# GpSimd's z work moved to other steps of the second pass, and one VectorE operation fewer in the first

## The chip, the core and the metric

The kernel runs on one core of a Trainium2 chip. The core has a matrix engine (PE, TensorE), a vector engine (DVE, VectorE), an activation engine (ACT, ScalarE), a general one (POOL, GpSimd), and queues that issue transfers (SP among them). The metric is the device time of one execution in microseconds, lower is better.

## The reference

The input x is one image of 512 x 512 pixels with 128 channels. Layer norms are taken over the channels of a pixel, `_ln` over the 16 channels of z.

```python
xn = _ln_c(x)                                        # 512 x 512 pixels, 128 channels
a = sigmoid((xn @ Wa1 + ba1) * (xn @ Wa2 + ba2))     # 16 channels
b = sigmoid((xn @ Wb1 + bb1) * (xn @ Wb2 + bb2))
g = sigmoid(xn @ Wg + bg)
z = einsum('bikc,bkjc->bijc', a, b)                  # 16 channels, 512 x 512
x = x + g * (_ln(z, ln2_g, ln2_b) @ Wz + bz)
...
t = x as 262144 tokens
t = t + ffn(_ln_t(t))   # 64 experts; softmax over the tokens, each expert takes its 8 best tokens
```

## The kernel before

Pixels are worked on in 256 groups of 128 x 8 pixels (8 tiles of 128 pixels x 128 channels). There are two passes and a short tail.

**First pass** (`body1`, lines 405 and following on each engine). Groups are loaded, VectorE takes the statistics of their tiles (`bn_stats`, line 875), and for every pair of groups it works out mean and inverse root in a chain of small operations on 128 x 16 numbers (`norm_op`, 14 of them, numbered 0 to 13), which are placed one by one between the statistics of the even step. The last one, number 13 (line 848), makes minus mean times root, stands at the head of the odd step, and signals `norm_ready`. GpSimd waits for that and normalises seven of the eight tiles of each group as x * root + shift (line 524); VectorE does the eighth (line 919). TensorE transposes the tiles and multiplies them with the weights, ScalarE applies the sigmoids, and the gates and a are written out; b stays on the chip.

**Second pass** (`body2`). One step handles one group n; u is its place in a row of 8 steps (`U2`). The 256 groups are 8 slabs of 32 groups, 4 rows each. z of the next slab is made while the present one is used, one of its 16 channels every second step. The order on each engine is written out by hand:

- VectorE in every step: multiplies the two halves of h with the gate (lines 1014 and 1022), which lets GpSimd add x (signals `gated_low` and `gated`), takes the eight largest logits of an earlier group and their places (lines 1030 and 1045), and takes the statistics of the eight tiles (line 1035), the first four after GpSimd's first half (`y_low`), the other four after the second (`y_ready`). In odd steps it also scales the logits of one group (line 1054, after the place search). In even steps it runs the chain of the pair (`root2_op`, helper lines 807 to 830; operations 0 and 1 near the head of the step, 2 to 10 between the statistics, 11 in the odd step) and takes one channel of z out of PSUM (`take_z`, lines 935 and 939). All operations of the chain read and write SBUF alone; the statistics have one input; the others named here read PSUM.
- GpSimd in every step: adds x to both halves (lines 590 and 592, 128 x 512 each). In steps 1 and 5 of the row it adds two channels of z to the running sum and the sum of squares (`add_step`, lines 548 and 551, four instructions). In steps 3 and 7 it normalises one batch of z of four groups (`make_zn`, lines 568 and 572), two batches ahead.
- TensorE in every step: transposes of the group before, logits, and h of the next group once `gated` is signalled (line 1368); in even steps a channel of z (line 1355), in steps 1 and 5 the transposes of the normalised batch of z (line 1361).
- VectorE at the end of a slab (row 3): the 12 operations of `zfin_op` on 128 x 256 numbers turn the sums into mean and root of the next slab, six in step 2 and six in step 3, placed between the statistics.

Of the kernel before, what the change touches and what calls it, by code (L numbers as in the profile page):

```python
# [41 lines left out]
CH1 = 13  # L42
# [10 lines left out]
def build(nc, x, Wa1, ba1, Wa2, ba2, Wb1, bb1, Wb2, bb2, ln2_g, ln2_b, Wg, bg, Wz, bz,  # L53
# [32 lines left out]
    with ctx:  # L86
# [284 lines left out]
        def zn_step(r, h, rr, u):  # L371


            if rr is None:
                return h, (r - h * (GS // U2)) * (U2 // ZB) + u // ZB + 2
            batch = (r * U2 + u) // ZB + 2
            return (batch // (GS // ZB), batch % (GS // ZB)) if batch < NG // ZB else None
# [119 lines left out]
        def _(pool):  # L497
# [17 lines left out]
            def body1(r):  # L515
                for u in range(U1):
# [6 lines left out]
                    for t in range(GT - 1):  # L523
                        norm = G.tensor_scalar(x_in[:, s, t], x_in[:, s, t], norm1[:, par, 0, i + t:i + t + 1],  # L524
                                               norm1[:, par, 1, i + t:i + t + 1], ALU.mult, ALU.add)
                        if t == HT - 1:
                            norm.then_inc(xn_low, 1)
# [52 lines left out]
            make_zn(0, 1, 1)  # L580

            def body2(r, h, rr):
                for u in range(U2):
# [9 lines left out]
                    for back in (3, 1) if u % ZB == 1 else ():  # L593
# [3 lines left out]
                    batch = zn_step(r, h, rr, u) if u % ZB == 3 and valid(n) else None  # L597
                    if batch:
                        make_zn(*batch, r * (U2 // ZB) + u // ZB + 2)
# [179 lines left out]
        def _(dve):  # L779
# [53 lines left out]
            def norm_op(i, par, base):  # L833
# [7 lines left out]
                elif i == 3:  # L841
                    V.scalar_tensor_tensor(mean, tmp1[:, 0], 0.5, st[:, :, 4], ALU.mult, ALU.add).then_inc(chain1, 1)
                elif i == 4:
                    spread_op(3, st, tmp1, EPS_C, 2).then_inc(chain1, 1)
                elif i < 13:
                    root_op(i - 5, tmp1[:, 1], y, tmp1[:, 3], tmp1[:, 2]).then_inc(chain1, 1)
                else:
                    V.scalar_tensor_tensor(mean, mean, -1.0, y, ALU.mult, ALU.mult).then_inc(norm_ready, 1)  # L848

            def body1(r):  # L850
                for u in range(U1):
# [33 lines left out]
                    else:  # L885
                        chain(13)
# [30 lines left out]
                    if valid(m):  # L917
                        dve.wait_ge(norm_ready, (r * (U1 // 2) + v // 2) + 1)
                        V.tensor_scalar(x_in[:, v % NX1, GT - 1], x_in[:, v % NX1, GT - 1],
                                        norm1[:, v // 2 % 2, 0, v % 2 * GT + GT - 1:v % 2 * GT + GT],  # L920
                                        norm1[:, v // 2 % 2, 1, v % 2 * GT + GT - 1:v % 2 * GT + GT],
                                        ALU.mult, ALU.add).then_inc(xn_own, 1)
# [60 lines left out]
            def body2(r, h, rr):  # L983
                for u in range(U2):
# [54 lines left out]
                    if bn:  # L1039
                        dve.wait_ge(y_low, n + 1)  # L1040
                    stats(0)
                    if valid(m):
                        dve.wait_ge(max_done, m + 1)
                        dve.sem_inc(dve_gate, 1)
                        V.max_index(out=place[:, b, s], in_max=cand[:, b, s, 0:K], in_values=psum[:, 6, :]).then_inc(cand_done, 1)  # L1045
# [10 lines left out]
                    if u == 2:  # L1056
                        finish(0)
                    if u == 3:
                        finish(6)
                    chain(2)  # L1060
                    if u == 2:
                        finish(1)
                    stats(1)
                    chain(3)
                    if u == 3:
                        finish(7)
                    stats(2)
                    chain(4)
                    if u == 2:
                        finish(2)  # L1070
                    if u == 3:
                        finish(8)
                    stats(3)
                    chain(5)
                    if u == 3:
                        finish(9)
                    if bn:
                        dve.wait_ge(y_ready, n + 1)
                    stats(4)
                    chain(6)  # L1080
                    if u == 2:
                        finish(3)
                    if u == 3:
                        finish(10)
                    stats(5)
                    chain(7)
                    if u == 2:
                        finish(4)
                    stats(6)
# [423 lines left out]
```

## Time and profile before

| what | value |
|---|---|
| median of 3 runs | 2846.76 us (2839.78 to 2856.62) |
| profiled execution, its own time | 2845.97 us |
| its span, first to last instruction | 2844.3 us |
| first pass | to about 1060 us of the span |
| second pass, first to last step of VectorE | 1143.3 to 2697.4 us |
| PE, DVE, ACT, POOL busy | 88%, 85%, 56%, 64% of the span |
| granted TensorE clock, mean | 0.951 |

"Busy" is the time in which an engine had an instruction in execution. An instruction that is held up after its start counts as busy. The releaser behind an idle time ("<-") is the instruction after whose end the waiting one could go on.

### The profile page before, as it was taken

The page shows a single profiled execution, that of the slowest core. Times are in us where ns is not written, and L with a number is a line of the kernel's source. Part 1 is how long each engine was busy: PE and PEld are TensorE (multiplying, and loading weights), DVE is VectorE, ACT ScalarE, POOL GpSimd, SP SyncE. Part 2 cuts the span into 40 slices and gives each one's busy share as a digit, 9 for nine tenths or more (in the row PEclk, how much of TensorE's full clock was granted, in tenths as well). Part 3 has the DMA queues.
Part 4 walks back from the last instruction along what each step waited for, and adds up shares of the span by engine and source line. Part 5 has one row for each costly group of instructions (what it writes and reads, how often), then busy time and mean ns, then how long its engine had stood idle before and what let it go on. Part 6 is the DMA issues. An engine that isn't in the chain of part 4 may idle for free. (4 is left out here: it accounts for less than half of the span.)

```text
span 2844.3 us, 74908 instructions
## 1 busy us (share of the span) xinstructions
PE 2492.0 (88%) x16595; PEld 2052.9 (72%) x16595; DVE 2419.6 (85%) x9699; ACT 1600.7 (56%) x4096; POOL 1833.7 (64%) x2714
## 2 busy tenths in 40 slices
PE   6999999999999985999999889999899999988816
PEld 5888888888888874677777667777676777766614
DVE  7999999999989971899999899998898899998941
ACT  4877777877777771454554445544444445444410
POOL 5988888888878863665665566655655656554520
PEclk9999999999999998999999999999999999999958
DMA  6888888888888864788887878878878878889916
GB/s 204 279 281 277 275 279 274 273 273 275 280 280 272 282 226 136 269 296 273 290 289 270 277 270 290 291 267 278 269 274 284 276 271 288 280 323 338 334 32 241
DMA packets 276026, 763.60 MB, mean 268 GB/s; under 512 B 45234, under 2 KB 78452, under 8 KB 275572
## 3 DMA queue, kind: packets, MB, share of 16 engines
q1 hardware_dynamic: 246988, 740.20, 77.1%
q10 hardware_dynamic: 28200, 19.35, 2.3%
q8 instruction: 104, 1.70, 0.2%
q14 instruction: 222, 1.82, 0.2%
q0 software_dynamic: 512, 0.53, 0.1%
HBM read 472.00 MB, written 287.97 MB: 267 GB/s over the span
## 5 line engine op out<-in xcount | busy, mean ns | idle before, releaser
L524 POOL TENSOR_SCALAR arena<-arena 128x128 f32<-128x128 f32 x1792 | 855.4, 492 | 194.2 <-DVE arena L848 194.2
L1326 PE MATMUL psum<-w_all,arena 128*128 128x192 f32 x4096 | 921.8, 330 | 0.1
L590 POOL TENSOR_TENSOR arena<-arena 128x512 f32<-128x512 f32 x256 | 326.1, 1274 | 571.0 <-DVE arena L1014 381.4
L1326 PEld LDWEIGHTS psum<-w_all,arena 128*128 128x128 f32 x4096 | 636.8, 196 | 40.8 <-ACT arena L672 0.3
L1323 PE MATMUL psum<-ident,arena 128*128 128x128 f32 x2048 | 573.0, 280 | 67.9 <-ACT arena L672 41.7
L1035 DVE BATCH_NORM_STATS2 arena<-arena 128x6 f32<-128x128 f32 x2048 | 518.3, 283 | 67.7 <-POOL arena L590 65.2
L743 ACT ACTIVATE arena<-psum 128x1024 f32<-128x1024 f32 x256 | 267.0, 1043 | 441.7 <-PE psum L1407 432.3
L875 DVE BATCH_NORM_STATS2 arena<-arena 128x6 f32<-128x128 f32 x2048 | 508.0, 279 | 5.7 <-issue 3.8
L1407 PE MATMUL psum<-w_exp,arena 128*128 128x64 f32 x4096 | 494.1, 275 | 0.0
L1407 PEld LDWEIGHTS psum<-w_exp,arena 128*128 128x128 f32 x4096 | 487.1, 195 | 0.0
L1368 PE MATMUL psum<-arena 64*128 64x512 f32 x1024 | 304.7, 673 | 113.7 <-DVE arena L1022 111.5
L663 ACT ACTIVATE arena<-psum 128x512 f32<-128x512 f32 x512 | 306.6, 599 | 137.7 <-PE psum L1326 129.2
L1323 PEld LDWEIGHTS psum<-ident,arena 128*128 128x128 f32 x2048 | 290.9, 142 | 123.4 <-issue 79.9
L1392 PEld LDWEIGHTS psum<-ident,arena 128*128 128x128 f32 x2048 | 241.2, 146 | 129.2 <-POOL arena L590 39.5
L592 POOL TENSOR_TENSOR arena<-arena 128x512 f32<-128x512 f32 x256 | 324.4, 1267 | 0.0
L1392 PE MATMUL psum<-ident,arena 128*128 128x128 f32 x2048 | 297.7, 286 | 29.7 <-ACT arena L743 14.2
L672 ACT ACTIVATE arena<-psum 128x512 f32<-128x512 f32 x512 | 308.2, 602 | 10.2 <-PE psum L1323 10.2
L1355 PEld LDWEIGHTS psum<-b_flat,arena 128*128 128x128 f32 x1024 | 196.0, 201 | 148.6 <-issue 110.3
L1355 PE MATMUL psum<-b_flat,arena 128*128 (+1 forms) x1024 | 270.5, 411 | 32.4 <-DMA arena<-aT_dram 28.9
L752 ACT ACTIVATE psum<-psum,arena 128x512 f32<-128x512 f32 x256 | 169.5, 662 | 187.2 <-DVE arena L1045 177.1
L736 ACT ACTIVATE arena<-psum,arena 128x64 f32<-128x64 f32 x1024 | 223.7, 329 | 66.8 <-issue 25.3
L667 ACT ACTIVATE arena<-psum 128x256 f32<-128x256 f32 x512 | 197.0, 385 | 75.0 <-DVE arena L870 68.4
(187 smaller groups left out, 3239.3 us busy)
## 6 DMA issues: line engine op xcount, KB each, us to landing
arena<-in_x_dram SPq DMA_DIRECT2D x512, 512.0 KB, 5.1
gate_dram<-arena SPq DMA_DIRECT2D x256, 512.0 KB, 5.8
arena<-gate_dram SPq DMA_DIRECT2D x256, 512.0 KB, 5.7
out_dram<-arena SPq DMA_DIRECT2D x256, 512.0 KB, 3.2
arena<-aT_dram SPq DMA_DIRECT2D x128, 256.0 KB, 5.3
aT_dram<-arena SPq DMA_DIRECT2D x64, 256.0 KB, 2.8
b_flat<-in_L_ffn_weight_dram ACTq DMA_DIRECT2D x64, 256.0 KB, 5.6
b_flat<-in_L_ffn_weight_dram SPq DMA_DIRECT2D x32, 512.0 KB, 11.5
```

The costliest lines, as they stand in the source:

```text
L524: norm = G.tensor_scalar(x_in[:, s, t], x_in[:, s, t], norm1[:, par, 0, i + t:i + t + 1], norm1[:, par, 1, i + t:i + t + 1], ALU.mult, ALU ...
L590: G.tensor_tensor(yg[:, s, 0:HT], yg[:, s, 0:HT], xg[:, s, 0:HT], ALU.add).then_inc(y_low, 1)
L592: G.tensor_tensor(yg[:, s, HT:GT], yg[:, s, HT:GT], xg[:, s, HT:GT], ALU.add).then_inc(y_ready, 1)
L663: A.activation(g_out[:, v % 4, half * HT:(half + 1) * HT].rearrange("p (b t) c -> p b t c", b=2), banks[:, :, :, 4 * C:], ACT.Sigmoid).the ...
L672: A.activation(xT1[:, half], psum[:, half, :], ACT.Copy, bias=1.0).then_inc(xt_ready, 1)
L875: last = V.bn_stats(st1[:, u // 2 % 2, u % 2 * GT + t], x_in[:, u % NX1, t])
L1035: last = V.bn_stats(st2[:, u // 2 % 2, u % 2 * GT + t], yg[:, u % NX, t])
L1323: xt = PE.transpose(psum[:, half, t * P:(t + 1) * P], x_in[:, u % NX1, half * HT + t], ident[:, :])
L1326: pr = PE.matmul(psum[:, 2 + 2 * half + t // 2, at:at + 4 * C + CZ], xT1[:, half, t * P:(t + 1) * P], w_all[:, :], start=True, stop=True)
L1355: last = PE.matmul(psum[:, bank, 0:SLAB], at_in[:, slot, k], ba_all[:, k, c, z_cols(slab)], start=(k == 0), stop=(k == KB - 1))
L1392: last = PE.transpose(psum[:, 2 + t // HT, t % HT * P:(t % HT + 1) * P], yg[:, v % NX, t], ident[:, :])
L1407: last = PE.matmul(psum[:, 4 + v % 2, t * E:(t + 1) * E], yT[:, t * P:(t + 1) * P], w_exp[:, :], start=True, stop=True)
```

## The change

- First pass: operation 3 of the chain makes minus the mean, operation 13 is gone, and root's last operation (12) signals `norm_ready` itself. The tiles are normalised as (x + minus mean) * root, with the same instructions.
- Second pass, GpSimd: the sums of z move from steps 1 and 5 to steps 2 and 6, the normalisation of z from steps 3 and 7 to steps 0 and 4, and it is made one batch ahead instead of two. So the extra work of GpSimd falls into even steps. One batch that was made ahead of the pass is left out there.
- Second pass, VectorE: in odd steps the logits are scaled first, then the place search, then the wait for `y_low` and the first statistics. In even steps the order is as before. The 12 operations of `zfin_op` all go into step 3, seven between the statistics and five in a row at its end.

```diff
-CH1 = 13
+CH1 = 12
...
-                return h, (r - h * (GS // U2)) * (U2 // ZB) + u // ZB + 2
-            batch = (r * U2 + u) // ZB + 2
+                return h, (r - h * (GS // U2)) * (U2 // ZB) + u // ZB + 1
+            batch = (r * U2 + u) // ZB + 1
...
-                        norm = G.tensor_scalar(x_in[:, s, t], x_in[:, s, t], norm1[:, par, 0, i + t:i + t + 1],
-                                               norm1[:, par, 1, i + t:i + t + 1], ALU.mult, ALU.add)
+                        norm = G.tensor_scalar(x_in[:, s, t], x_in[:, s, t], norm1[:, par, 1, i + t:i + t + 1],
+                                               norm1[:, par, 0, i + t:i + t + 1], ALU.add, ALU.mult)
...
-            make_zn(0, 1, 1)
...
-                    for back in (3, 1) if u % ZB == 1 else ():
+                    for back in (4, 2) if u % ZB == 2 else ():
...
-                    batch = zn_step(r, h, rr, u) if u % ZB == 3 and valid(n) else None
+                    batch = zn_step(r, h, rr, u) if u % ZB == 0 and valid(n) else None
                     if batch:
-                        make_zn(*batch, r * (U2 // ZB) + u // ZB + 2)
+                        make_zn(*batch, r * (U2 // ZB) + u // ZB + 1)
...
-                    V.scalar_tensor_tensor(mean, tmp1[:, 0], 0.5, st[:, :, 4], ALU.mult, ALU.add).then_inc(chain1, 1)
+                    V.scalar_tensor_tensor(mean, tmp1[:, 0], -0.5, st[:, :, 4], ALU.mult, ALU.subtract).then_inc(chain1, 1)
...
-                elif i < 13:
-                    root_op(i - 5, tmp1[:, 1], y, tmp1[:, 3], tmp1[:, 2]).then_inc(chain1, 1)
                 else:
-                    V.scalar_tensor_tensor(mean, mean, -1.0, y, ALU.mult, ALU.mult).then_inc(norm_ready, 1)
+                    root_op(i - 5, tmp1[:, 1], y, tmp1[:, 3], tmp1[:, 2]).then_inc(chain1 if i < 12 else norm_ready, 1)
...
-                    else:
-                        chain(13)
...
-                    if bn:
+                    if bn and u % 2 == 0:
                         dve.wait_ge(y_low, n + 1)
-                    stats(0)
-                    if valid(m):
-                        dve.wait_ge(max_done, m + 1)
-                        dve.sem_inc(dve_gate, 1)
-                        V.max_index(out=place[:, b, s], in_max=cand[:, b, s, 0:K], in_values=psum[:, 6, :]).then_inc(cand_done, 1)
+                    if u % 2 == 0:
+                        stats(0)
...
+                    if valid(m):
+                        dve.wait_ge(max_done, m + 1)
+                        dve.sem_inc(dve_gate, 1)
+                        V.max_index(out=place[:, b, s], in_max=cand[:, b, s, 0:K], in_values=psum[:, 6, :]).then_inc(cand_done, 1)
+                    if bn and u % 2 == 1:
+                        dve.wait_ge(y_low, n + 1)
+                    if u % 2 == 1:
+                        stats(0)
+                    chain(2)
+                    stats(1)
+                    if u == 3:
                         finish(0)
...
+                    if u == 3:
+                        finish(7, 8, 9, 10, 11)
                     chain(10)
```

## Rows read from the trace of the kernel before

**Rows 1.** Busy time by stretch: both passes and the last slab.
```profile
core 0: us, PE busy (x) PEld busy (x) DVE busy (x) ACT busy (x) POOL busy (x), PEclk, DMA share, GB/s
100.00:1000.00 900.00, 848.09 (x5556) 763.43 (x5555) 819.28 (x3777) 708.48 (x1611) 742.42 (x1556) 0.98 0.86 277
1400.00:2400.00 1000.00, 911.10 (x5994) 711.91 (x5996) 909.75 (x3302) 489.72 (x1413) 602.16 (x562) 0.97 0.82 279
2600.00:2690.00 90.00, 73.90 (x485) 56.17 (x484) 79.89 (x293) 40.58 (x117) 44.32 (x36) 0.92 0.97 356
```
**Rows 2.** Waits, second pass (1130 to 2690 us): total us, times, longest us.
```profile
PE psum L1368 <- DVE arena L1022: 111.5, 147, 3.7
DVE arena L1035 <- POOL arena L590: 65.0, 179, 1.1
```
**Rows 3.** Timeline, VectorE, first pass: start us, us, engine, line, operation.
```profile
510.81 0.17 DVE L820 SCALAR_TENSOR_TENSOR arena<-arena 128x16 f32<-128x16 f32 x1
511.13 0.18 DVE L848 SCALAR_TENSOR_TENSOR arena<-arena 128x16 f32<-128x16 f32 x1
511.22 0.87 DVE L875 BATCH_NORM_STATS2 arena<-arena 128x6 f32<-128x128 f32 x4
...
516.67 0.28 DVE L813 TENSOR_TENSOR arena<-arena 128x16 f32<-128x16 f32 x1
```
**Rows 4.** Timeline, GpSimd, first pass (in brackets: idle before, and releaser).
```profile
503.39 6.71 POOL L524 TENSOR_SCALAR arena<-arena 128x128 f32<-128x128 f32 x14 [0.89 <-DVE arena L848]
511.51 1.21 POOL L524 TENSOR_SCALAR arena<-arena 128x128 f32<-128x128 f32 x2 [1.41 <-DVE arena L848]
```
**Rows 5.** Timeline, VectorE, second pass: steps 2, 3 and 4 of a row.
```profile
1736.18 0.67 DVE L1014 TENSOR_TENSOR arena<-psum,arena 128x512 f32<-128x512 f32 x1
1738.94 0.29 DVE L1035 BATCH_NORM_STATS2 arena<-arena 128x6 f32<-128x128 f32 x1 [0.65 <-POOL arena L590]
1743.27 0.69 DVE L1014 TENSOR_TENSOR arena<-psum,arena 128x512 f32<-128x512 f32 x1
1745.45 0.29 DVE L1035 BATCH_NORM_STATS2 arena<-arena 128x6 f32<-128x128 f32 x1 [0.20 <-POOL arena L590]
1748.28 0.67 DVE L1014 TENSOR_TENSOR arena<-psum,arena 128x512 f32<-128x512 f32 x1
1751.39 0.35 DVE L829 SCALAR_TENSOR_TENSOR arena<-arena 128x16 f32<-128x16 f32 x1
1754.85 0.69 DVE L1014 TENSOR_TENSOR arena<-psum,arena 128x512 f32<-128x512 f32 x1
```
**Rows 6.** Timeline, GpSimd, the same stretch: sums, normalisation, addition of x.
```profile
1734.52 0.72 POOL L548 TENSOR_TENSOR arena<-arena,b_flat 128x256 f32<-128x256 f32 x1
1736.90 0.78 POOL L551 TENSOR_TENSOR arena<-arena 128x256 f32<-128x256 f32 x1
1746.60 1.28 POOL L568 TENSOR_TENSOR arena<-b_flat,arena 128x512 f32 x1
1748.14 1.06 POOL L572 TENSOR_TENSOR arena<-arena 128x512 f32<-128x512 f32 x1 [0.27 <-POOL arena L568]
1750.44 1.27 POOL L592 TENSOR_TENSOR arena<-arena 128x512 f32<-128x512 f32 x1
```
**Rows 7.** Two lines of the chain, second pass: count, ns min/median/max.
```profile
L829 DVE SCALAR_TENSOR_TENSOR arena<-arena x126: 154/345/1014, 1156.4 to 2682.9; 128x16 f32<-128x16 f32 x126
L830 DVE SCALAR_TENSOR_TENSOR arena<-arena x126: 156/175/178, 1157.6 to 2683.4; 128x16 f32<-128x16 f32 x126
```
**Rows 8.** Timeline at a slab's end: steps 2 to 5, GpSimd's normalisation.
```profile
1684.24 0.67 DVE L1014 TENSOR_TENSOR arena<-psum,arena 128x512 f32<-128x512 f32 x1
1693.02 0.69 DVE L1014 TENSOR_TENSOR arena<-psum,arena 128x512 f32<-128x512 f32 x1
1700.18 0.67 DVE L1014 TENSOR_TENSOR arena<-psum,arena 128x512 f32<-128x512 f32 x1
1700.27 1.27 POOL L568 TENSOR_TENSOR arena<-b_flat,arena 128x512 f32<-128x512 f32 x1 [3.91 <-DVE arena L820]
1700.77 0.80 DVE L825 TENSOR_TENSOR arena<-arena 128x16 f32<-128x16 f32 x1
1708.04 0.69 DVE L1014 TENSOR_TENSOR arena<-psum,arena 128x512 f32<-128x512 f32 x1
```

More of the change, by code:

```diff
@@ L919, in body1 @@
                         V.tensor_scalar(x_in[:, v % NX1, GT - 1], x_in[:, v % NX1, GT - 1],
+                                        norm1[:, v // 2 % 2, 1, v % 2 * GT + GT - 1:v % 2 * GT + GT],
                                         norm1[:, v // 2 % 2, 0, v % 2 * GT + GT - 1:v % 2 * GT + GT],
-                                        norm1[:, v // 2 % 2, 1, v % 2 * GT + GT - 1:v % 2 * GT + GT],
-                                        ALU.mult, ALU.add).then_inc(xn_own, 1)
+                                        ALU.add, ALU.mult).then_inc(xn_own, 1)
                     if even:
@@ L1055, in body2 @@
                                         root.unsqueeze(2).to_broadcast([P, GT, E]), ALU.mult).then_inc(logit_ready, 1)
-                    if u == 2:
+                    if valid(m):
[9 more added lines that the diff above has]
+                    if u == 3:
                         finish(0)
+                    chain(3)
+                    stats(2)
                     if u == 3:
-                        finish(6)
-                    chain(2)
-                    if u == 2:
                         finish(1)
-                    stats(1)
-                    chain(3)
+                    chain(4)
+                    stats(3)
                     if u == 3:
[L1066 to L1069, printed above, removed]
                         finish(2)
-                    if u == 3:
-                        finish(8)
-                    stats(3)
                     chain(5)
-                    if u == 3:
-                        finish(9)
                     if bn:
@@ L1079, in body2 @@
                     stats(4)
+                    if u == 3:
+                        finish(3)
                     chain(6)
-                    if u == 2:
-                        finish(3)
+                    stats(5)
                     if u == 3:
-                        finish(10)
-                    stats(5)
+                        finish(4)
                     chain(7)
-                    if u == 2:
-                        finish(4)
                     stats(6)
+                    if u == 3:
+                        finish(5)
                     chain(8)
+                    stats(7)
                     if u == 3:
-                        finish(11)
-                    stats(7)
+                        finish(6)
                     chain(9)
-                    if u == 2:
-                        finish(5)
                     step = z_step(r, h, rr, u) if u % 2 == 0 and bn else None
@@ L1099, in body2 @@
                         take_z(*step, 7)
+                    if u == 3:
+                        finish(7, 8, 9, 10, 11)
                     chain(10)
```

## Prediction

> **What bounds the kernel now.** I read the busy time by stretch first [rows 1]. In both passes TensorE and VectorE are busy 91 to 94% of the time, so the view alone does not say which of them paces; transfers take 82 to 86% of the queues' time and move faster still in the last slab (356 GB/s), so they are not the bound. The waits of the second pass decide it [rows 2]: TensorE waits 111.5 us for VectorE's gate (line 1022), while what VectorE waits for longest is 65.0 us for GpSimd's addition of x. VectorE paces, and GpSimd's lateness is its largest wait.
>
> The timeline shows where that wait lies [rows 5]. An odd step takes 1748.28 - 1743.27 = 5.01 us with 0.20 us of waiting in it. An even step with number 2 takes 1743.27 - 1736.18 = 7.09 us, of which 0.65 us is waiting; one with number 4 takes 1754.85 - 1748.28 = 6.57 us. Four steps (0 to 3) so take 6.57 + 5.01 + 7.09 + 5.01 = 23.68 us. GpSimd is late in step 2 because the sums of step 1 end only at 1736.90 + 0.78 = 1737.68 us, 1.50 us after the step began [rows 5, 6].
>
> The third thing to see is a hidden wait, inside busy time. Line 829 runs 0.345 us in the median, line 830, the same form right after it, 0.175 us [rows 7]. The long one starts at 1751.39 and ends at 1751.74; GpSimd's line 592 ends at 1750.44 + 1.27 = 1751.71 [rows 5, 6]. At a slab's end line 825 lasts 0.80 us, from 1700.77 to 1701.57, and GpSimd's line 568 ends at 1701.54 [rows 8]. So a chain operation that meets a running GpSimd instruction ends just after that instruction does. Line 830 never exceeds 0.178 us in 126 cases: in the kernel before, GpSimd has nothing left to do in an even step once line 592 is over, and operations 3 to 10 of the chain run alone.
>
> **The change, part by part.** The sum is made against the profiled execution's own 2845.97 us (span 2844.3, 1.7 us around it), 0.8 us under the median.
>
> *First pass.* Line 848 goes, once per pair, 128 times. Line 820 starts at 510.81, and the statistics behind line 848 at 511.22, 0.41 us later [rows 3]. Without line 848 and its wait, the statistics could follow about 0.10 us behind line 820 (the distance of 511.22 to 511.13): 0.31 us saved, 128 x 0.31 = 40 us at most. It is on the path, as VectorE has no gap of note there. GpSimd has room: 0.89 to 1.41 us of idle time per pair before line 524 [rows 4]. TensorE idles 52 of 900 us [rows 1], 5.8%, more than the 3.8% (0.31 of about 8 us per pair) that is asked, but it waits in some half steps already, so part may be lost. I take 36 us, bounds 20 and 40. Sign and order of the normalisation cost nothing: same instructions and shapes.
>
> *Odd steps.* The wait of 0.20 us goes, since 1.3 us of logits and place search now stand ahead of the first statistics: 0.19 us a step. What is late next is the second half (line 592), which ends before the fifth tile's turn.
>
> *GpSimd's extra work in even steps.* It issues no transfers, and behind it on its queue stands only the next step's addition of x, which now starts long after it is over: the lateness in step 2 goes, and an even step without any extra work takes 6.57 less 0.07 (line 825 then meets nothing) = 6.50 us. But the work now starts when line 592 ends, about 3.4 us into the step (1751.71 - 1748.28), and VectorE reaches operation 2 at 3.1 us. From there to the end of the step it needs 1754.85 - 1751.39 = 3.46 us for nine chain operations, seven statistics and the z copy [rows 5], some 0.35 to 0.4 us per chain operation with its statistics. These operations now meet GpSimd's instructions.
>
> The trace of before has no row of this meeting at length, so I bound it. If each operation waits for the running instruction, one gets through per GpSimd instruction. The sums last 1737.68 - 1734.52 = 3.16 us with four instructions [rows 6]; four or five chain operations pass in that time, where alone they need 1.5 to 1.8 us: loss 1.35 to 1.7 us. The normalisation lasts 1746.60 to 1749.20, 2.60 us with two instructions and a gap of 0.27; two or three operations pass, worth 0.7 to 1.0 us: loss 1.6 to 1.9 us. The other end is a fixed surcharge: in the first pass, between GpSimd's short instructions, a chain operation takes 0.28 us against 0.17 [rows 3], 0.11 more, and six or seven operations make 0.7 us. And zero, if GpSimd gave way. I take the first reading, because lines 829 and 825 meet the same kind of long GpSimd instruction and end with it [rows 5 to 8]; 1.65 us for step 0 and 1.65 us for step 2.
>
> The Trainium skill, "SBUF — State Buffer", section "Who interferes with whom", speaks against this change: a VectorE instruction with two SBUF inputs contends with a GpSimd instruction that reads SBUF, and whichever starts second is fully blocked, not slowed. The trace agrees with the 0.80 us of line 825. By that rule the loss is the one taken; by a surcharge the kernel would come out faster than before (below).
>
> Four regular steps: step 0 6.50 + 1.65 = 8.15 (+1.58), step 2 8.15 (+1.06), odd steps -0.38: +2.26 us; bounds, with the ends of both losses, 1.8 and 2.6. I take 2.2. There are 7 slabs that make a next z, with 6 such fours each besides the two at the slab's end: 42 x 2.2 = 92 us.
>
> *Slab's end.* Before, steps 2, 3 and 4 took 8.78, 7.16 and 7.86 us [rows 8]. Straight-line code there makes a plain even step 0.3 us shorter, 6.2. After: step 2 7.8, step 4 7.8; step 3 4.8 plus 12 operations, seven at the 0.36 us that each cost before ((7.16 - 5.0) / 6) and five in a row, each waiting for the one before, at an estimated 0.5: 5.0, so 9.8. Steps 2 to 4: 25.4 against 23.8. Step 0 before them loses about 1.5, step 6, with one channel's sums only, nothing, three odd steps win 0.19 each: +2.6 us, bounds 0 and 5; seven times 18 us. GpSimd's 3.91 us wait for the finish goes but is no gain of its own: it is in the 7.86.
>
> *Last slab.* No sums; seven times +1.5 - 0.4: +8 us. The batch left out ahead of the pass: nothing, as the first h does not need it. One batch ahead instead of two: GpSimd ends it about 6.1 us into step 0, TensorE transposes it after the gate of step 1, about 9.5 us: hidden, with 3 us to spare.
>
> Sum: 2845.97 - 36 + 92 + 18 + 8 = 2928 us. Bounds: 2845.97 - 40 + 42 x 1.8 + 7 = 2889 and 2845.97 - 20 + 42 x 2.6 + 35 + 11 = 2981.
>
> **Rivals.**
> - *The surcharge.* VectorE gets in between, at 0.7 us per even step: step 0 +0.6, step 2 +0.1, odd -0.38, so +0.3 per four steps; about 13 us, slab ends -3: 2820 us. For it: the 0.28 us of the first pass. Against it: those GpSimd instructions are short (6.71 us for 14 [rows 4], 0.48 each), so waiting for the end of one looks like 0.1 us there too. Chance 0.09.
> - *GpSimd gives way.* The chain passes at 0.175 us, no loss. Four steps win 0.07 + 0.59 + 0.38 = 1.04: 42 x 1.04 = 44, slab ends 15, last slab 3: 2846 - 36 - 62 = 2748 us. The kernel turns faster wherever an even step loses less than about 0.85 us (0.53 from the pass itself, a third of a us from the first pass's 36). Against it: rows 7. Chance 0.06.
> - *The work does not land where it is put.* If the sums waited for ScalarE's squares, they would slip into the odd step, and nothing but the first pass's gain and the odd waits would be left: about 2800 us. Against it: ScalarE is busy under half of this pass [rows 1]. Chance 0.03.
> - *TensorE is slowed too.* Its share falls to about 83%; if the granted clock fell with it, z and h would come late and the time would pass 2985 us. Against it: the last slab, at 82% busy, has 0.92 [rows 1]. Chance 0.04.
>
> **How the numbers follow.** The forecast, VectorE held up in even steps, has 0.78, and it lies above 2860 us throughout. About 0.5% (14 us) is what a measurement of this kernel can tell from no change. Slower: 0.78 + 0.04, same 0.05 (a mix of surcharge and blocking), faster 0.13. Predicted 2928 us, the range 2870 to 2985 us: the bounds, a little wider below, where blocked time may hide other gaps of VectorE.
>
> **What would show it.** Lines 807 to 830 of the second pass should rise from 0.175 us to medians of 0.3 to 0.9 us in even steps, their ends at the ends of lines 548, 551, 568 and 572; even steps near 8.1 us, odd ones at 4.8; the wait of line 1035 for line 590 nearly gone; TensorE's wait for line 1022 grown to over 200 us; the first pass 30 to 40 us shorter and line 848 gone. The prediction is wrong if lines 830 to 819 stay at 0.175 us beside running GpSimd instructions, or if the even steps grow by under 0.9 us.

## The result, and the profile after

The changed kernel takes 2925.8 us (median of 4 runs, 2922.07 to 2930.93), the one before 2847.82 us beside it: a ratio of 1.0277 (95% interval 1.0256 to 1.0297). The forecast was 2928 us. The profiled execution's span grew from 2844.3 to 2920.3 us, by 76.

Busy time by stretch, after; the columns and stretches are those of [rows 1], without the last slab.

```profile
100.00:1000.00 900.00, 848.43 (x5576) 768.83 (x5575) 801.30 (x3680) 709.51 (x1617) 742.97 (x1563) 0.98 0.87 278
1400.00:2400.00 1000.00, 878.19 (x5708) 689.61 (x5707) 955.00 (x3139) 467.85 (x1343) 570.17 (x535) 0.95 0.77 264
```

In the second pass VectorE is busier (955.00 against 909.75 us of 1000) and does less (3139 instructions against 3302); TensorE and GpSimd are less busy. In the first pass VectorE does its work in 18 us less per 900, and TensorE's 848 us have not moved: nothing was gained there.

Waits of the second pass, after (1130 to 2770 us), and for [rows 2]:

```profile
PE psum L1360 <- DVE arena L1017: 160.2, 113, 4.9
POOL arena L568 <- DVE arena L819: 6.3, 1, 6.3
DVE arena L1030 <- POOL arena L589: 3.3, 7, 0.9
```

VectorE hardly waits for GpSimd's addition of x any more (3.3 us, 65.0 before), and GpSimd no longer waits at the slab's end (the one wait of 6.3 us left ends at 1131 us, ahead of the pass's first step). TensorE waits longer for VectorE's gate. So the waits that the change was aimed at are gone, and the time is longer.

Where the time went is seen in the first steps of a slab's last row, which answers to [rows 5, 6 and 8]. Line numbers shift between the kernels: line 829 here is the operation that was line 830 in [rows 7], and line 828 here was line 829. First VectorE's timeline, after: step 0 starts at 1701.23, step 1 at 1709.20, step 2 at 1713.90, step 3 at 1721.54, step 4 at 1731.18.

```profile
1701.23 0.68 DVE L1009 TENSOR_TENSOR arena<-psum,arena 128x512 f32<-128x512 f32 x1
...
1704.75 1.08 DVE L829 SCALAR_TENSOR_TENSOR arena<-arena 128x16 f32<-128x16 f32 x1
...
1706.41 0.69 DVE L808 TENSOR_SCALAR arena<-arena 128x16 int32<-128x16 int32 x1
...
1709.20 0.68 DVE L1009 TENSOR_TENSOR arena<-psum,arena 128x512 f32<-128x512 f32 x1
...
1713.90 0.67 DVE L1009 TENSOR_TENSOR arena<-psum,arena 128x512 f32<-128x512 f32 x1
...
1717.41 0.53 DVE L829 SCALAR_TENSOR_TENSOR arena<-arena 128x16 f32<-128x16 f32 x1
...
1718.10 0.54 DVE L806 TENSOR_SCALAR arena<-arena 128x16 int32<-128x16 int32 x1
...
1718.90 0.63 DVE L808 TENSOR_SCALAR arena<-arena 128x16 int32<-128x16 int32 x1
...
1719.67 0.54 DVE L810 TENSOR_TENSOR arena<-arena 128x16 f32<-128x16 f32 x1
...
1721.54 0.68 DVE L1009 TENSOR_TENSOR arena<-psum,arena 128x512 f32<-128x512 f32 x1
...
1731.18 0.69 DVE L1009 TENSOR_TENSOR arena<-psum,arena 128x512 f32<-128x512 f32 x1
```

And GpSimd's timeline of the same steps (L568 and L572 normalise z, L548 and L551 are the sums):

```profile
1704.52 1.27 POOL L568 TENSOR_TENSOR arena<-b_flat,arena 128x512 f32<-128x512 f32 x1
1705.97 1.09 POOL L572 TENSOR_TENSOR arena<-arena 128x512 f32<-128x512 f32 x1 [0.18 <-POOL arena L568]
...
1717.19 0.73 POOL L548 TENSOR_TENSOR arena<-arena,b_flat 128x256 f32<-128x256 f32 x1
1717.87 0.74 POOL L551 TENSOR_TENSOR arena<-arena 128x256 f32<-128x256 f32 x1
1718.77 0.72 POOL L548 TENSOR_TENSOR arena<-arena,b_flat 128x256 f32<-128x256 f32 x1 [0.17 <-issue]
1719.45 0.73 POOL L551 TENSOR_TENSOR arena<-arena 128x256 f32<-128x256 f32 x1
```

Read the ends. In step 2 GpSimd's instructions end at 1717.92, 1718.61, 1719.49 and 1720.18, VectorE's four operations at 1717.94, 1718.64, 1719.53 and 1720.21, each 0.02 to 0.04 us later. One operation passes per GpSimd instruction. They take 2.24 us where four alone take 0.70 [rows 7]: 1.54 us lost. In step 0 two pass beside the two long instructions, 1.77 us for 0.35: 1.42 lost. GpSimd's own durations are within 0.04 us of those of [rows 6].

Over the whole pass the same four lines carry the loss, and the other operations of the chain take no longer than before (line 812 stands for them). Groups of lines by form, VectorE, second pass, after: count, busy us, mean ns, idle before.

```profile
L829 DVE SCALAR_TENSOR_TENSOR arena<-arena 128x16 f32<-128x16 f32 x127 | 95.3, 750 | 3.3 <-issue 3.3
L808 DVE TENSOR_SCALAR arena<-arena 128x16 int32<-128x16 int32 x127 | 75.8, 597 | 14.6 <-issue 0.4
...
L806 DVE TENSOR_SCALAR arena<-arena 128x16 int32<-128x16 int32 x127 | 40.0, 315 | 0.0
L810 DVE TENSOR_TENSOR arena<-arena 128x16 f32<-128x16 f32 x127 | 39.1, 308 | 1.0 <-issue 0.8
L812 DVE TENSOR_TENSOR arena<-arena 128x16 f32<-128x16 f32 x127 | 22.2, 175 | 0.7 <-issue 0.7
```

Together they are 0.58 + 0.42 + 0.14 + 0.13 = 1.27 us longer in the mean even step. By place, in the mean of the 42 rows of four steps in the table below, the four are 1.55 us longer in step 2, where 0.59 us of waiting went, and lines 829 and 808 are 1.33 us longer in step 0, where the first operation of the chain (line 825 before, 824 after) fell from 0.34 to 0.17 us. That leaves about the +0.95 and +1.28 us of the table.

In the first pass line 848 is gone, which [rows 3] showed, but a wait stands in its place. VectorE's timeline, first pass, after:

```profile
508.98 0.63 DVE L867 TENSOR_TENSOR arena<-arena 128x256 f32<-128x256 f32 x1 [0.33 <-issue]
...
513.17 0.62 DVE L867 TENSOR_TENSOR arena<-arena 128x256 f32<-128x256 f32 x1
...
515.60 0.17 DVE L819 SCALAR_TENSOR_TENSOR arena<-arena 128x16 f32<-128x16 f32 x1
515.68 0.87 DVE L872 BATCH_NORM_STATS2 arena<-arena 128x6 f32<-128x128 f32 x4
516.87 0.65 DVE L867 TENSOR_TENSOR arena<-arena 128x256 f32<-128x256 f32 x1 [0.32 <-issue]
```

ScalarE's timeline of the same stretch, after:

```profile
508.38 0.46 ACT L687 ACTIVATE b_flat<-arena 128x256 f32 x1
...
513.83 0.38 ACT L666 ACTIVATE arena<-psum 128x256 f32<-128x256 f32 x1 [0.53 <-DVE arena L867]
...
516.28 0.46 ACT L687 ACTIVATE b_flat<-arena 128x256 f32 x1
```

The statistics now follow line 819 by 0.08 us. But behind four of them VectorE waits 0.32 us, until its product (line 867) may overwrite what ScalarE's sigmoid (line 687) reads: the product starts 0.13 us after the sigmoid's end, at 516.87 after 516.74. ScalarE's copy in turn waited 0.53 us for the product before, which pushes its sigmoid back. Product, copies, sigmoid and next product are a loop through one buffer. VectorE's waits ahead of the product (100 to 1000 us), in the kernel before:

```profile
DVE arena L870 <- ACT b_flat L688: 6.4, 8, 0.9
...
DVE arena L870 <- issue: 1.1, 6, 0.3
```

The same waits in the changed kernel. Of the 49.2 us in all, 40.1 us end 0.13 us behind a sigmoid, whichever name the view gives; the other 9.1 us are 26 waits of 0.35 us at two fixed steps of each turn of 16, whose cause the view does not show:

```profile
DVE arena L867 <- issue: 37.1, 84, 1.1
...
DVE arena L867 <- ACT b_flat L687: 12.1, 21, 1.0
```

The steps as a table. A step is the distance between the starts of VectorE's first gate instruction (line 1014 before, 1009 after); means over the 42 rows of four that are not at a slab's end or in the last slab.

| | before | after | forecast of the change | measured |
|---|---|---|---|---|
| step 0 | 6.77 | 8.05 | +1.58 | +1.28 |
| step 1 | 4.97 | 4.69 | -0.19 | -0.28 |
| step 2 | 7.08 | 8.03 | +1.06 | +0.95 |
| step 3 | 5.25 | 4.98 | -0.19 | -0.27 |
| 42 fours | | | +92 | +70 |
| seven slab ends | 51.25 each | 52.98 each | +18 | +12 |
| last slab | | | +8 | -0.4 |
| start of the second pass's first step | 1143.3 | 1137.8 | -36 | -5.5 |

### The profile page after: what moved, and what is told of

It reads as the page before. It is cut to its first block, busy times and chain, and to the rows that moved or that the text cites. A ratio compares the mean times of both kernels' runs of the same rounds, so it can differ in the third digit from the quotient of the medians.

```text
span 2920.3 us, 74501 instructions
## 1 busy us (share of the span) xinstructions
PE 2510.0 (86%) x16595; PEld 2077.8 (71%) x16595; DVE 2534.1 (87%) x9571; ACT 1600.6 (55%) x4096; POOL 1828.4 (63%) x2714
## 4 chain that ended last, share of the span: by engine, by line
DVE 25%; issue 20%; PE 6%; POOL 5%; DVEq 2%; ACT 1%; DMA 1%; ACTq 0%; POOLq 0%; SPq 0%
DVE arena L1030 7%; DVE arena L1051 4%; POOL arena L589 4%; DVE arena L1025 3%; PE psum L1399 2%; DVE arena L1009 2%; DVE arena L828 1%; DVE arena L829 1%; PE psum L1384 1%; PE psum L1360 1%; DVE arena L808 1%; PE psum L1347 1%; PE psum L1391 1%; DVE arena L810 1%; DVE arena L819 1%
## 5 line engine op out<-in xcount | busy, mean ns | idle before, releaser
L1030 DVE BATCH_NORM_STATS2 arena<-arena 128x6 f32<-128x128 f32 x2048 | 503.2, 281 | 12.8 <-POOL arena L589 3.3
L872 DVE BATCH_NORM_STATS2 arena<-arena 128x6 f32<-128x128 f32 x2048 | 506.6, 278 | 0.4 <-issue 0.3
L1360 PE MATMUL psum<-arena 64*128 64x512 f32 x1024 | 319.3, 703 | 161.2 <-DVE arena L1017 160.2
L1315 PEld LDWEIGHTS psum<-ident,arena 128*128 128x128 f32 x2048 | 292.2, 143 | 116.3 <-issue 100.8
L1384 PEld LDWEIGHTS psum<-ident,arena 128*128 128x128 f32 x2048 | 253.8, 151 | 133.8 <-issue 53.1
L1384 PE MATMUL psum<-ident,arena 128*128 128x128 f32 x2048 | 305.8, 293 | 36.9 <-ACT arena L742 23.6
```

The source lines that it names most:

```text
L872: last = V.bn_stats(st1[:, u // 2 % 2, u % 2 * GT + t], x_in[:, u % NX1, t])
L1030: last = V.bn_stats(st2[:, u // 2 % 2, u % 2 * GT + t], yg[:, u % NX, t])
L1315: xt = PE.transpose(psum[:, half, t * P:(t + 1) * P], x_in[:, u % NX1, half * HT + t], ident[:, :])
L1360: last = PE.matmul(psum[:, half, :], znT[rows, u // ZB % 2, u % ZB], w_z[rows].rearrange("p t c -> p (t c)"), start=True, stop=True)
L1384: last = PE.transpose(psum[:, 2 + t // HT, t % HT * P:(t % HT + 1) * P], yg[:, v % NX, t], ident[:, :])
```

## The experiments

The first step's start and the length of the second pass are read from each profiled execution. Kernels with the same code in a pass differ: by up to 7 us in the second pass's length, and in the first step's start by 6 us with the first pass of before (1137.4 to 1143.3) and by 10 us with that of after (1137.8 to 1148.1). Differences below some 10 us in it say nothing, and the 5.5 us of the table above are no gain.

**Each half alone.** The first-pass part alone:

```diff
-CH1 = 13
+CH1 = 12
...
-                        chain(13)
```


> The kernel before with the first pass's part of the change alone (line 848 gone, 12 operations). The forecast's theory, VectorE paces the first pass: 36 us less, about 2811 us, the second pass starting near 1107 us. The rival that the trace after suggests, VectorE waits for ScalarE's sigmoid before its product (one buffer between them) and gives the gain back: 5 us less, about 2841 us, second pass from 1138 us, with waits of 0.3 to 0.6 us ahead of the product in the odd step.

Measured: 2842.81 us, ratio 0.9994 (0.9981 to 1.0007); first step at 1148.1 us. The waits ahead of the product are there:

```profile
DVE arena L868 <- issue: 40.6, 95, 0.9
...
DVE arena L868 <- ACT b_flat L688: 14.7, 14, 2.2
```

And the second-pass part alone, the changed kernel with the first pass of before:

```diff
-CH1 = 12
+CH1 = 13
...
+                    else:
+                        chain(13)
```


> The changed kernel with the first pass of before. Theory (VectorE is held up in even steps, the two passes are independent): the second pass lasts as in the changed kernel, 1636 us between its first and last step, total about 2931 us; even steps 8.07 us, odd ones 4.70 us. Rival (the shift of the first pass's end or of the program's code matters to the second): second pass differs from 1636 us by more than 10 us.

Measured: 2930.3 us, 1.0302 (1.0277 to 1.0328); medians of steps 0 to 3 are 7.94, 4.71, 8.08 and 4.70 us, against 7.98, 4.70, 8.07 and 4.70 in the changed kernel. The passes are independent, all of the loss is the second's, and the operation taken out of the first brings nothing by itself.

**VectorE's order alone.** The kernel before with the new order of the odd steps, GpSimd's work where it was:

```diff
-                    if bn:
+                    if bn and u % 2 == 0:
...
+                    if bn and u % 2 == 1:
+                        dve.wait_ge(y_low, n + 1)
+                    if u % 2 == 1:
+                        stats(0)
```


> The kernel before with VectorE's new order in odd steps alone; GpSimd's work and the finish stay where they were. Odd steps should take 4.70 us instead of 5.0. Theory A, GpSimd's addition of x is then late by as much more in the next even step (its work of the odd step ends no earlier): even steps with number 2 grow from 7.09 to about 7.35, total 2846 - 38 + 25 = about 2832 us. Theory B, the waits are independent: 128 x 0.3 = 38 us less, about 2808 us.

Measured: 2836.26 us, 0.9976 (0.996 to 0.9991). Odd steps fall from 5.00 to 4.71 us, even ones rise from 6.66 and 7.09 to 6.94 and 7.37: what the odd step gains, the next even step gives back. The mean four is 24.05 us against 24.08. The number is theory A's, the way is not: the wait for the addition of x does not grow in the even steps (0.57 us in the mean step 2, 0.60 before). The loss sits inside busy time once more. The first operation of the chain, line 825, now starts while GpSimd's extra work of the odd step still runs, and rises from 0.34 to 0.56 us in step 0 and from 0.21 to 0.48 in step 2. In a step that follows a normalisation it ends at 1743.31, 0.04 us after GpSimd's line 572. VectorE's timeline:

```profile
1742.62 0.69 DVE L825 TENSOR_TENSOR arena<-arena 128x16 f32<-128x16 f32 x1
```

GpSimd's:

```profile
1742.21 1.06 POOL L572 TENSOR_TENSOR arena<-arena 128x512 f32<-128x512 f32 x1 [0.27 <-POOL arena L568]
```

**Reading taken away.** The changed kernel with GpSimd's sums and normalisation of z replaced by memsets of about the same number in the same places; z's sums and its normalisation are left out.

```diff
-                    G.tensor_tensor(z_sum, z_sum, z[:, par, c, :], ALU.add).then_inc(z_summed, 1)
+                    G.memset(idle_cells, 0.0).then_inc(z_summed, 1)
...
-                    G.tensor_tensor(z_var, z_var, z_sq[:, slot], ALU.add).then_inc(z_summed, 1)
+                    G.memset(z_both, 0.0).then_inc(z_summed, 1)
...
+                G.memset(zn_flat, 0.0).then_inc(zn_half, 1)
...
+                G.memset(zn_flat, 0.0).then_inc(zn_ready, 1)
```


> The changed kernel with GpSimd's sums and normalisation of z replaced, at the same places and with the same signals, by memsets that write SBUF and read nothing (about 0.5 to 0.6 us each, four for the sums, three for the normalisation); z's sums and its normalisation are left out of the computation. Theory, VectorE's operations are held up by GpSimd instructions that read SBUF: chain operations back to 0.175 us, even steps 6.4 us, total about 2770 us. Rival 1, any running GpSimd instruction holds them up: even steps near 7.6 us, total about 2880 us. Rival 2, even steps are long because of signals and order, not of the port: 8.07 us and 2926 us as before.

Measured: 2808.78 us, 0.988 (0.9862 to 0.9898); the second pass takes 1517.1 us against 1636.1. Steps 0 to 3 have medians of 6.55, 4.70, 7.15 and 4.70. The time lies between the 2770 us of the theory and the 2880 us of the first rival. VectorE's timeline in a step 2, with four memsets (lines 834, 811, 813 and 815 are 829, 806, 808 and 810 of the changed kernel):

```profile
1775.73 0.17 DVE L834 SCALAR_TENSOR_TENSOR arena<-arena 128x16 f32<-128x16 f32 x1
...
1776.05 0.56 DVE L811 TENSOR_SCALAR arena<-arena 128x16 int32<-128x16 int32 x1
...
1776.95 0.45 DVE L813 TENSOR_SCALAR arena<-arena 128x16 int32<-128x16 int32 x1 [0.33 <-DVE arena L811]
...
1777.54 0.18 DVE L815 TENSOR_TENSOR arena<-arena 128x16 f32<-128x16 f32 x1
```

GpSimd's timeline of the same step:

```profile
1775.49 0.63 POOL L552 MEMSET arena<- 128x640 f32 x1
1776.06 0.53 POOL L555 MEMSET arena<- 128x512 f32 x1
1776.73 0.63 POOL L552 MEMSET arena<- 128x640 f32 x1 [0.15 <-POOL arena L555]
1777.31 0.55 POOL L555 MEMSET arena<- 128x512 f32 x1
```

Operations with two inputs (lines 834 and 815) pass beside a running memset in 0.17 us: what held them up in the changed kernel is that GpSimd reads. The two with one input (811 and 813) still end 0.02 to 0.04 us after the memset, in every step 2 (0.56 and 0.45 us in the mean) and not in step 0 (0.18 each), where the memsets meet other operations. From the start of line 811 to that of line 815 a step 2 so takes 1.49 us and the step 0 before it 0.83, which is why step 2 stays at 7.15. The memsets are also shorter than the work they stand for, so the 119 us are not the price of the reading alone; that the two-input operations go free is.

**The loop of the first pass.** If product and sigmoid set the pace, the place of the product must matter. In the odd step it stands behind the fourth statistics; here it is moved back:

```diff
-                    product(n - 7, u - 7)
+                    if even:
+                        product(n - 7, u - 7)
...
                     stats(7)
                     if even:
                         chain(11)
+                    else:
+                        product(n - 7, u - 7)
```

On the kernel before, as a control:

> The kernel before, first pass: VectorE's product (line 870) of the odd step placed after the eighth tile's statistics instead of after the fourth; nothing else. Control for the next run. In the kernel before VectorE hardly waits at the product (7.5 us in all), so moving it alone changes little: first step of the second pass at 1143 us, within 8 us, total 2844 us, if VectorE paces the first pass. If the loop of product and sigmoid paces already, 15 to 30 us less.

and with the first-pass part:

> The first pass's part of the change (12 operations) with the product of the odd step placed late as in the control. Theory, the gain of 0.31 us per pair is lost because the next product then waits for ScalarE's sigmoid of the group before (single buffer between them): with the product moved 0.8 us later the wait goes and the gain appears: first step of the second pass 20 to 35 us earlier than 1143 us, total 2812 to 2825 us. Rival, TensorE or the transfers pace the first pass: first step at 1138 to 1148 us still, total about 2842 us.

Measured: alone 2854.65 us, 1.0044 (1.0028 to 1.0059); with the part 2829.81 us, 0.9952 (0.9933 to 0.9971), first step at 1129.5 us, 14 us earlier than 1143 and short of the 20 to 35 expected. The second pass takes 1551.5 and 1556.4 us, as before. The part alone brings nothing, the late product alone costs 0.4%, and together they gain 0.5%. But the wait did not go, as the theory had it. With the part and the late product:

```profile
DVE arena L868 <- ACT b_flat L688: 44.4, 85, 2.0
```

Of these waits for the sigmoid (43.5 us by their ends), 37.1 us now stand in the even step; in the changed kernel 31.2 of 40.1 us stood in the odd one. The wait moved to the other half of the loop.

Next the sixth place, together with the first-pass part and VectorE's order of the odd steps in the second pass:

```diff
                     stats(5)
                     if even:
                         chain(9)
+                    else:
+                        product(n - 7, u - 7)
```


> The kernel before with three edits: the first-pass part of the change, VectorE's new order in odd steps of the second pass, and in the first pass the product of the odd step set behind the sixth statistics (it stood behind the fourth; with it behind the eighth the products came alternately 4.13 and 3.46 us apart, and the short distance was the one held up by ScalarE). Theory: the loop product, ScalarE's copies, sigmoid, next product is what takes the gain of the first pass back, and it binds where the products come unevenly; here they should come some 3.7 and 3.8 us apart, VectorE's waits ahead of the product fall to under 30 us, the second pass's first step starts at 1118 to 1124 us (1129.5 with the late product, 1148.1 with the part alone, 1143.3 before), and the time is 1122 + 1546.6 (second pass as with the odd order alone) + 148 (the rest) = 2817 us. Rival: something else than this loop holds the first pass at 1130; then the waits may move, but the first step stays at 1128 to 1131, and the time is 2825 us.

Measured: 2814.14 us, 0.9902 (0.9874 to 0.9931); first step at 1118.2 us, second pass 1541.3. Time and first step are as the theory had them. The waits ahead of the product, to be held against the pairs above, fall to 38.0 us, not to under 30:

```profile
DVE arena L868 <- ACT b_flat L688: 20.6, 40, 1.6
DVE arena L868 <- issue: 17.4, 58, 0.6
```

And the fifth, in a kernel that is the best one below but for this place:

```diff
                     stats(4)
                     if even:
                         chain(8)
+                    else:
+                        product(n - 7, u - 7)
```


> The same with the product of the odd step behind the fifth statistics. Known so far, with the first-pass part: behind the fourth the second pass's first step starts at 1148.1 us, behind the sixth at 1118.2, the seventh 1135.8, the eighth 1129.5. By the loop of products and sigmoids the fifth place gives spacings between those of the fourth (3.70 and 4.16 us) and the sixth (3.75 and 3.77), and a first step between the two, about 1133 us. If the order of places means nothing beyond hitting or missing something else, it can lie anywhere from 1115 to 1150. Second pass 1530 us in either case, the time 2796 to 2828, by the loop 2811 us.

Measured: 2824.1 us, 0.9934 (0.9915 to 0.9953), 13 us over the forecast by the loop, with the first step near its 1133 us; the run does not tell the two readings apart.

All places side by side. Spacing is the median distance of a product from the one before it, in the odd and the even step; the wait is what ends 0.13 us behind a sigmoid; both are from 100 to 1000 us in the first run of each line. The first pass runs in turns of 16 steps, and the mean turn (13 of them, from the 41st product on) counts the long spacings at its head too, which the medians leave out.

| product of the odd step, behind statistics | spacings, us | wait for the sigmoid, us | mean turn, us | first step at, us |
|---|---|---|---|---|
| 4th, line 848 still there (before) | 3.89, 3.78 | 7.5 | 65.0, 64.8, 64.9, 64.9 | 1143.3, 1141.4, 1140.6, 1137.4 |
| 8th, line 848 still there | 4.60, 3.22 | 12.1 | 65.2 | 1147.1 |
| 4th | 3.70, 4.15 | 46.3 | 65.5, 65.0, 64.8 | 1148.1, 1141.3, 1137.8 |
| 5th | 3.70, 4.08 | 29.9 | 64.9 | 1136.5 |
| 6th | 3.75, 3.77 | 28.2 | 63.4, 63.6 | 1118.2, 1121.0 |
| 7th | 3.90, 3.74 | 23.6 | 64.8 | 1135.8 |
| 8th | 4.10, 3.44 | 43.5 | 64.2, 64.3 | 1129.5, 1129.3 |

With the sixth place and the part the first pass ends some 20 us sooner than before, of the 36 that the forecast had counted on for the part alone, and the rival by which something else holds the pass at 1130 falls. The same operations at another place so change the pass by 20 us, and by the code the place of the product reaches the other engines only through the signal that ScalarE's copy and sigmoid wait for. That the loop is a bound is argued from this; it is not shown by the wait, which is shortest at the seventh place, where the turn is no shorter than at the fourth. Nor does evenness order the places: the seventh is nearly as even as the sixth and some 15 us later. What holds it stays open, and places less than 10 us apart are not told apart.

**GpSimd's work shared out over the odd steps.** The kernel before with the odd order; each odd step gets half of the normalisation and the sums of the channel just made (the part on the sums is shown):

```diff
...
-                    for back in (3, 1) if u % ZB == 1 else ():
-                        step = z_step(r, h, rr, u - back)
+                    step = z_step(r, h, rr, u - 1) if u % 2 == 1 else None
```


> The kernel before with VectorE's new order in odd steps, and GpSimd's extra work kept in odd steps but shared out evenly: each odd step takes one half of a normalisation and one channel's sums (2.8 and 2.5 us instead of 3.2 and 2.6). Theory, GpSimd's lateness of the odd step is what the even step pays: even steps with number 2 fall from 7.37 (odd order alone) to about 6.95, those with number 0 from 6.94 to 6.85, total about 2812 us. Rival, the even step is set by its chain alone: 2836 us as with the odd order alone.

Measured: 2874.72 us, 1.0113 (1.0095 to 1.013); even steps 7.84 and 7.39 us. The sum of squares (line 551) comes too early for ScalarE's square, and the normalisation (569) for TensorE's transposes of the batch before. GpSimd's waits, second pass:

```profile
POOL arena L551 <- ACT arena L709: 57.9, 54, 1.6
POOL arena L569 <- PE psum L1369: 32.3, 28, 3.5
```

So the edit put new waits where it took work away: GpSimd falls behind and VectorE waits for it 83.6 us. The same with the first-pass part and the late product, so the edits of the two runs together (the product's is repeated):

```diff
                     stats(7)
                     if even:
                         chain(11)
+                    else:
+                        product(n - 7, u - 7)
```

> The kernel of the shared-out work with the first pass's part of the change and the late product as well. If the passes are independent and both theories hold: about 2812 - 27 = 2785 us. If the first pass is paced by TensorE: 2811 us.

Measured: 2863.75 us, 1.0071 (1.0055 to 1.0088); first step at 1129.3 us, the gain of the late product again.

**One instruction in an even step.** The kernel of the run with the sixth place, with two differences: the last sum of step 1 alone moves to step 2, behind the addition of x, and the product stands at the seventh place. The first of them:

```diff
-                    for back in (3, 1) if u % ZB == 1 else ():
+                    for back, parts in {1: ((3, (0, 1)), (1, (0, 1) if at_end else (0,))),
+                                        2: () if at_end else ((2, (1,)),)}.get(u % ZB, ()):
...
```


> As the run with the middle product and the odd order, with two differences: the product of the odd step stands behind the seventh statistics, and GpSimd's last sum of step 1 (the sum of squares of the later channel, one instruction of about 0.78 us) moves into step 2, behind the addition of x; at a slab's end it stays in step 1. Theory: one GpSimd instruction in an even step holds up one operation of the chain, for half of its duration or so, 0.4 us, while the addition of x of step 2 comes 0.78 us earlier; so step 2 falls from a median of 7.37 us (odd order alone) to 7.0, 42 x 0.37 = 15 us in all, the second pass takes 1531 us and the time is 1123 + 1531 + 148 = 2802 us. Rival 1: an instruction in an even step costs as much as it takes, step 2 stays at 7.35 us and the time is 2818 us. Rival 2: one instruction slips past the chain with nothing held up, step 2 is 6.6 us, the time 2786 us. For the product: first step at 1118 to 1124 us by the loop, at 1128 to 1131 if something else holds the first pass.

Measured: 2815.44 us, 0.9895 (0.987 to 0.992). Step 2 is 7.06 us in the median against 7.37 with the odd order alone, the second pass 1529.8 us against 1541.3 to 1546.6. In the mean step 2 one operation of the chain (line 836) takes 0.53 us instead of 0.175, and the wait ahead of the first statistics falls from 0.57 us to 0.02: one instruction costs one held operation, 0.35 us, and saves 0.56 us of lateness. Both rivals for the step fall. The time is 13 us over the forecast, and the first step, at 1135.8 us, fits neither forecast for the seventh place.

**Both halves together.** The same with the product at the sixth place:

```diff
                     stats(5)
                     if even:
                         chain(9)
+                    else:
+                        product(n - 7, u - 7)
```

> The two best halves together: first pass with the first-pass part of the change and the odd step's product behind the sixth statistics (first step of the second pass at 1118.2 us), second pass with VectorE's odd order and one of GpSimd's sums moved into step 2 (1529.8 us). If the passes are independent: 1118 + 1530 + 148 = 2796 us, a ratio of 0.983 to the kernel before. If the early end of the first pass is given back in the second: 1118 + 1545 + 148 = 2811 us.

Measured: 2801.48 us, 0.9864 (0.9842 to 0.9886), first step at 1121.0, second pass 1527.2: faster than both kernels, by 1.4% than the one before. In its step 2 one operation is held up and the next is free. VectorE's timeline:

```profile
1736.17 0.53 DVE L836 SCALAR_TENSOR_TENSOR arena<-arena 128x16 f32<-128x16 f32 x1
...
1736.86 0.17 DVE L813 TENSOR_SCALAR arena<-arena 128x16 int32<-128x16 int32 x1
```

GpSimd's timeline, its one sum there, which ends at 1736.67, 0.03 us ahead of line 836:

```profile
1735.95 0.72 POOL L553 TENSOR_TENSOR arena<-arena 128x256 f32<-128x256 f32 x1
```

A second buffer for the product, which might open the loop of the first pass, was not tried.

## Why the prediction came out where it did

The total was 2 us off, but two of its terms were wrong by more than 20 us each, in opposite directions, so that it came this near is luck. The mechanism that carries the slowdown was right.

- *VectorE held up in even steps, one operation per GpSimd instruction:* this held. Lines 829, 806, 808 and 810 end with GpSimd's instructions: between 1150 and 2600 us, 303 of the 306 instructions of lines 548, 551, 568 and 572 have one held operation each that ends within 0.12 us of them. All of the loss is in the second pass. The forecast loss of 1.65 us per even step was 1.54 and 1.42 in the steps read (1.55 and 1.33 in the mean).
- *Regular fours, +2.2 us, bounds 1.8 and 2.6:* this term failed on its size. Measured were 1.67 us (70 us instead of 92), below the lower bound. A third of the difference to the 2.26 worked out is the step 0 that was read: 6.57 us, where the mean step 0 of before takes 6.77. Another third is the length of the even steps after the change, put 0.1 us too high each, and the last the odd steps, which gain 0.28 each instead of 0.19: the idle time shown behind the eight largest starts at that instruction's end, but VectorE's next instruction otherwise starts some 0.09 us ahead of that end (after the change line 1046 starts at 1711.09, where line 1025 ends at 1711.18), so a wait costs 0.09 more than its row shows.
- *Slab ends, +18 us:* 12 us. Steps 2, 3 and 4 took 7.69, 9.69 and 7.61 us in the mean, forecast 7.8, 9.8 and 7.8. The five operations in a row, put at 0.5 us each without a row for it, came 0.57 us apart. *Last slab, +8 us:* -0.4. Step 0 lost 1.03 us there instead of 1.5, and the odd steps gained more than 0.2 each: they took 5.18 and 5.96 us before and 4.96 and 4.70 after.
- *First pass, -36 us, bounds 20 and 40:* this step failed. It went by the operation's length and VectorE's small idle time, and by TensorE's room. What was late next was ScalarE's sigmoid, through the one product buffer: waits of 7.5 us ahead of the product became 49.2, 40.1 of them behind the sigmoid (100 to 1000 us). The part alone gives 0.9994, no change. That the wait is there and that the product's place brings up to 20 us back is shown; that the loop takes the whole gain is argued.
- *Marks:* odd steps at 4.70 us (forecast 4.8), even ones at 7.98 and 8.07 (8.1) and the wait for the addition of x gone, as forecast. TensorE's wait for the gate grew to 160.2 us, not to over 200; and four lines of the chain rose, not nine, since GpSimd's extra work was over after two to four of them.
- *Rivals:* a surcharge of 0.7 us per even step and GpSimd giving way fall with the timeline of the step; the work landed where it was put; TensorE's granted clock in the second pass is 0.95 against 0.97, and the time did not pass 2985 us.

## What to carry to other kernels

An engine's wait for another is not gained by moving the other's work beside the first one's own: see first whether the two hold each other up, and look for that inside busy time, where ends coincide and no idle time is shown. Where the first engine has both a lateness to lose and operations to be held up, move as many instructions as the lateness is worth (here one of six gained 0.2 to 0.3 us per four steps over the odd order alone, all six lost 1.7 against the kernel before). And before an operation is counted as saved, follow each buffer behind it to the next engine that must let go of it.

## What was not expected of the hardware

- A memset on GpSimd, which reads nothing, let VectorE's two-input operations pass in 0.17 us, but held up its one-input integer operations on 128 x 16 numbers, 0.56 and 0.45 us instead of 0.175 in step 2. The Trainium skill, "SBUF — State Buffer", section "Who interferes with whom", states both: two inputs contend only with a GpSimd instruction that reads, and tensor_scalar can enter modes that take the whole shared pair of ports. The trace agrees in what is held up and what passes; that such a mode is the reason for the integer operations no run here shows.
- GpSimd did not slow down: its sums took 0.73 us in the median after the change (0.73 and 0.74 before) and the two instructions of its normalisation 1.28 and 1.06 us (the same before), with VectorE's operations waiting. Nor did it shut VectorE out: where two instructions of GpSimd follow each other directly, the operation that waits goes in between, once per instruction.
